# Quantised cross-attention: turned weights, queries and keys copied from PSUM as 32-bit words, all by ScalarE

### What is the reference?

```python
def _fq_sym(x, axis):
    s = jnp.max(jnp.abs(x), axis=axis, keepdims=True) / 127.0
    s = jnp.maximum(s, 1e-08)
    q = jnp.clip(jnp.round(x / s), -127.0, 127.0) * s
    return x + jax.lax.stop_gradient(q - x)

def _fq_unsigned(x, axis):
    s = jnp.max(x, axis=axis, keepdims=True) / 255.0
    s = jnp.maximum(s, 1e-08)
    q = jnp.clip(jnp.round(x / s), 0.0, 255.0) * s
    return x + jax.lax.stop_gradient(q - x)
...
q = _fq_sym(q, axis=-1)
k = _fq_sym(k, axis=-1)
v = _fq_sym(v, axis=2)
attn = jnp.einsum('bhqd,bhkd->bhqk', q, k)
attn = jax.nn.softmax(attn.astype(jnp.float32), axis=-1)
attn = _fq_unsigned(attn, axis=-1)
out = jnp.einsum('bhqk,bhkd->bhqd', attn, v)
out = jnp.transpose(out, (0, 2, 1, 3)).reshape(B, N, C)
return out @ Wp + bp
```

### What does the change do?

The turned weights, queries and keys are copied out of PSUM as 32-bit words (two bf16 to a word) instead of as bf16, and ScalarE makes all copies of the turned weights, where VectorE made those of units 1, 4, 7, 10 and 13. The first query copy and the first key copies of the stage, before the loop, stay as they were. `bank_bf(i)` is `bank[i].bitcast(BF16)`.

```diff
--- before.py
+++ after.py
@@ -2612,7 +2612,6 @@
         k_clear = sem("k_clear")
         qt_made, kt_made, qt_kept, kt_kept = (sem(n) for n in ("qt_made", "kt_made", "qt_kept", "kt_kept"))
 
-        t_kept_d = sem("t_kept_d")
         s_made, top_ready, bias_ready, exp_done, round_ready, t_made, t_kept, inv_ready, pv_made, pv_kept = (
             sem(n) for n in ("s_made", "top_ready", "bias_ready", "exp_done", "round_ready", "t_made", "t_kept",
                              "inv_ready", "pv_made", "pv_kept"))
@@ -2620,15 +2619,10 @@
             sem(n) for n in ("att_ready", "att_turned", "att_kept_a", "att_kept_d", "out_made", "y_part", "closed"))
 
         TURN_Q, TURN_K = 4, 6
-        ON_VECTOR = (1, 4, 7, 10, 13)
-
-        def wait_kept(eng, hp, u):
-
-            before = sum(v < u for v in ON_VECTOR)
-            if u in ON_VECTOR:
-                eng.wait_ge(t_kept_d, len(ON_VECTOR) * hp + (before + 1))
-            else:
-                eng.wait_ge(t_kept, (UNITS - len(ON_VECTOR)) * hp + (u - before + 1))
+
+        def words(t):
+
+            return t.bitcast(F32)
 
         def pairs_of(eng, pair):
 
@@ -2721,9 +2715,9 @@
                 def turn_probs(hp, u, first=False):
                     pe.wait_ge(round_ready, UNITS * hp + (u + 1))
                     if u > 1:
-                        wait_kept(pe, hp, u - 2)
+                        pe.wait_ge(t_kept, UNITS * hp + (u - 1))
                     elif not first:
-                        wait_kept(pe, hp - 1, UNITS + u - 2)
+                        pe.wait_ge(t_kept, UNITS * hp + (u - 1))
                     for m in range(B):
                         mm = nc.tensor.transpose(core.bank_bf(4 + u % 2)[:, m * 128:(m + 1) * 128],
                                                  e_big[u % 2][:, m * 128:(m + 1) * 128], core.ident_bf[:])
@@ -2732,7 +2726,7 @@
                 def mix(hp, u, first=False, more=True):
 
                     p, j = u // B, u % B
-                    wait_kept(pe, hp, u)
+                    pe.wait_ge(t_kept, UNITS * hp + (u + 1))
                     if j == 0 and p == 0 and not first:
                         pe.wait_ge(pv_kept, 2 * hp - 1)
                     if j == 0 and p == 1:
@@ -2817,12 +2811,12 @@
             def _(act):
                 def keep_q(hp, s):
                     act.wait_ge(qt_made, hp + 1)
-                    nc.scalar.copy(q_t[s][:], core.bank_bf(7)).then_inc(qt_kept, 1)
+                    nc.scalar.copy(words(q_t[s][:]), bank[7]).then_inc(qt_kept, 1)
 
                 def keep_k(hp, s):
                     act.wait_ge(kt_made, hp + 1)
-                    nc.scalar.copy(k_own[s][0][0:HW], core.bank_bf(7)[0:HW])
-                    nc.scalar.copy(k_own[s][1][HW:2 * HW], core.bank_bf(7)[HW:2 * HW]).then_inc(kt_kept, 1)
+                    nc.scalar.copy(words(k_own[s][0][0:HW]), bank[7][0:HW])
+                    nc.scalar.copy(words(k_own[s][1][HW:2 * HW]), bank[7][HW:2 * HW]).then_inc(kt_kept, 1)
 
                 def exps(hp, u):
                     p, j = u // B, u % B
@@ -2834,7 +2828,7 @@
 
                 def keep_probs(hp, u):
                     act.wait_ge(t_made, UNITS * hp + (u + 1))
-                    nc.scalar.copy(e_t[u % 2][:].rearrange("p m n -> p (m n)"), core.bank_bf(4 + u % 2)).then_inc(t_kept, 1)
+                    nc.scalar.copy(words(e_t[u % 2][:].rearrange("p m n -> p (m n)")), bank[4 + u % 2]).then_inc(t_kept, 1)
 
                 def pair(hp, s, first, more):
                     for u in range(UNITS):
@@ -2842,8 +2836,7 @@
                             exps(hp, u + 1)
                         elif more:
                             exps(hp + 1, 0)
-                        if u not in ON_VECTOR:
-                            keep_probs(hp, u)
+                        keep_probs(hp, u)
                         if more and u == TURN_Q:
                             keep_q(hp + 1, 1 - s)
                         if more and u == TURN_K:
@@ -2938,10 +2931,6 @@
                     dve.wait_ge(exp_done, UNITS * hp + (u + 1))
                     vec.tensor_scalar(e_big[u % 2][:], e[u % 2][:], ROUND, -ROUND, ALU.add, ALU.add).then_inc(round_ready, 1)
 
-                def keep_probs(hp, u):
-                    dve.wait_ge(t_made, UNITS * hp + (u + 1))
-                    vec.tensor_copy(e_t[u % 2][:].rearrange("p m n -> p (m n)"), core.bank_bf(4 + u % 2)).then_inc(t_kept_d, 1)
-
                 def keep_mix(hp, p):
                     dve.wait_ge(pv_made, 2 * hp + (p + 1))
                     vec.tensor_copy(att[:, :, bass.ds(hp * 2 * D + p * D, D)],
```

### Where does the old version spend its time?

The page is one execution under the profiler, slowest core; times in us unless marked ns, Lnnn a source line. Parts: engine busy times, 40 slices in busy tenths (PEclk is TensorE's granted clock), DMA queues, the critical chain, the costliest instruction groups (busy, mean ns, idle before and its releaser), DMA issues. The chain is left out here.

```text
span 1812.3 us, 28768 instructions
## 1 busy us (share of the span) xinstructions
PE 1459.7 (81%) x10767; PEld 992.3 (55%) x10823; DVE 1102.7 (61%) x1838; ACT 835.3 (46%) x1703; POOL 513.1 (28%) x720
## 2 busy tenths in 40 slices
PE   6739999999986578979998869999997567676535
PEld 4427777778874233344444657777776344444323
DVE  4778888986425557546523233334335888888866
ACT  3336555664433245531101014434443788988734
POOL 1699999998801610000000000000001111111100
PEclk9869999998778679979999989999998898988867
DMA  3221333213110440033231420001000000000000
GB/s 91 76 50 27 77 83 82 56 34 85 31 36 15 59 64 11 2 113 102 82 101 50 145 81 25 30 23 35 23 26 18 1 2 1 0 0 0 1 0 24
DMA packets 88873, 79.80 MB, mean 44 GB/s; under 512 B 57311, under 2 KB 71775, under 8 KB 88559
## 3 DMA queue, kind: packets, MB, share of 16 engines
q1 hardware_dynamic: 88271, 78.07, 16.7%
q10 hardware_dynamic: 504, 0.41, 0.2%
HBM read 64.43 MB, written 7.47 MB: 40 GB/s over the span
## 5 line engine op out<-in xcount | busy, mean ns | idle before, releaser
L426 POOL TENSOR_TENSOR a_x_blocks<-a_x_blocks,a_xt_blocks 64x31 f32<-64x31 f32 (+15 forms) x248 | 198.1, 799 | 19.4
L421 POOL TENSOR_TENSOR a_xt_blocks<-a_l_blocks,a_x_blocks 64x31 f32<-64x31 f32 (+15 forms) x248 | 176.3, 711 | 64.0 <-DMA a_l_blocks<-delta_blocks 44.1
L2182 PE MATMUL psum<-c_xw,c_w_qkv 128*128 128x512 f32 x384 | 165.3, 593 | 0.0
L2830 ACT ACTIVATE e_e<-psum,e_bias,e_q_scale 128x1024 f32<-128x1024 f32 x128 | 154.6, 1208 | 22.6 <-POOL e_bias L2681 21.3
L2934 DVE TENSOR_REDUCE e_top<-psum 128x1 f32<-128x1024 f32 x128 | 156.2, 1221 | 10.0 <-PE psum L2716 8.7
L2672 POOL MEMSET e_k_own<- 64x1024 bf16 x4 | 3.8, 945 | 554.7 <-POOLq L62 554.5
L2716 PE MATMUL psum<-e_k_own,e_q_t 128*128 128x512 bf16 x215 | 79.1, 439 | 64.2 <-ACT e_e L2830 60.4
L2681 POOL TENSOR_SCALAR e_bias<-e_top,e_q_neg 128x1 f32<-128x1 f32 x128 | 53.2, 415 | 261.7 <-DVE e_top L2934 261.7
L2182 PEld LDWEIGHTS psum<-c_xw,c_w_qkv 128*128 128x128 f32 x384 | 72.8, 190 | 91.2 <-issue 90.9
L2728 PEld LDWEIGHTS psum<-ident_bf,e_e_big 128*128 128x128 bf16 x1024 | 66.6, 106 | 102.3 <-DVE e_e_big L2939 99.7
L2412 PE MATMUL psum<-x_chan,d_w_qkv 128*128 128x512 f32 x256 | 116.3, 598 | 0.0
(11 more groups left out here) (431 smaller groups left out, 3202.6 us busy)
## 6 DMA issues: line engine op xcount, KB each, us to landing
a_alpha<-delta_alpha SPq DMA_DIRECT2D x16, 512.0 KB, 5.2
c_mix<-expert_weights SPq DMA_DIRECT2D x16, 512.0 KB, 4.1
c_aw<-expert_weights SPq DMA_DIRECT2D x16, 512.0 KB, 3.9
c_w_qkv<-in_expert_qkv SPq DMA_DIRECT2D x16, 384.0 KB, 4.6
d_w_qkv<-in_heads_qkvo SPq DMA_DIRECT2D x16, 384.0 KB, 3.2
b_stack<-b_parts SPq DMA_DIRECT2D x90, 64.0 KB
a_w_qk<-in_delta_heads SPq DMA_DIRECT2D x8, 256.0 KB, 4.3
a_w_v<-in_delta_heads SPq DMA_DIRECT2D x8, 256.0 KB, 5.6
```

Of the source, the lines that this page charges most:

```text
L421: gp.tensor_tensor(outer[here, 0:below, 0:j + 1], l_blocks[here, j, j + 1:].unsqueeze(2).broadcast_to([LANES, below, j + 1]), x_blocks[her ...
L426: gp.tensor_tensor(x_blocks[here, j + 1:, 0:j + 1], x_blocks[here, j + 1:, 0:j + 1], outer[here, 0:below, 0:j + 1], ALU.subtract).then_inc ...
L2182: mm = nc.tensor.matmul(bank[2 * kind + half][:], w_slot[p][:, kind, ct, :], xw[p][:, ct, cols(half)], start=False, stop=True, skip_group_ ...
L2830: nc.scalar.activation(e[u % 2][:], psum[:, 2 * (u % 2) * BANK:(2 * (u % 2) + 2) * BANK], ACT.Exp, bias=bias[u % 2][:], scale=q_scale[:, b ...
```

### How long did it take before?

| | |
|---|---|
| time, median of 3 runs | 1801.89 us (1801.33 to 1802.82) |
| the profiled execution's own time | 1814.06 us |
| its span | 1812.3 us |
| TensorE busy | 1459.7 us (81%) |
| VectorE (DVE) busy | 1102.7 us (61%) |
| ScalarE (ACT) busy | 835.3 us (46%) |
| GpSimd (POOL) busy | 513.1 us (28%) |
| mean granted TensorE clock | 0.89 |

### What was expected?

The chain from an exponential to the one two units later was taken as the bound: sixteen units of 1.96 us plus 1.6 us make 33.0 us a pair instead of 36.7; eight pairs save 30 us, giving 1772 us, between 1758 and 1786.

### What happened to the run time?

The edit saved 1.1% of the run time.

The changed kernel took 1781.05 us (median of 4 runs, 1778.66 to 1785.48), the kernel before 1801.61 us in the same comparison: a ratio of 0.989, with a 95% interval of 0.9868 to 0.9911. It is 20.6 us faster. The profiled executions differ by more, 1812.3 against 1779.7 us of span, but 12.4 us of that lie ahead of this stage, where the two kernels are the same (the first exponential of the stage starts at 1414.68 and at 1402.29 us), so the stage is read by itself here. From its first to its last exponential it takes 294.5 us before and 271.7 us after.

The account below looks back on a forecast made before the run.

Parts of the forecast that it names:

- The copy would take at most 0.59 us: ScalarE's copies out of PSUM as 128x512 words: at most 0.59 us each instead of 1.01 us, 19 per pair of heads.
- The way to the other side: All copies on ScalarE, words as slow as bf16: 37.5 us a pair, 1808 us; chance of slower 0.03.
- Neither engine would set the pace: In the cross-attention loop ScalarE needs 1.7 us and VectorE 1.8 us a unit, both below the chain between exponentials.
- 1.96 us a unit: Cross-attention loop: 1.86 us a unit from the chain plus 0.1 us for long GpSimd biases; sixteen units are 31.4 us.
- the undisturbed chain: Exponential to the one two units later, via scores, maximum and bias, with ScalarE and VectorE free: 3.72 us.
- The query and key copies and the turns beside them, 1.6 us a pair: Work beside the sixteen units of each pair of heads, estimated to add 1.6 us to their 31.4 us.
- The sum: Cross-attention stage: a pair takes 33.0 us instead of 36.7 us; 8 pairs x 3.7 us is 30 us, so 1772 us.

### Why was the prediction right, and where its sum was off?

The forecast was 1772 us and faster; measured were 1781.05 us against 1801.61 us, faster by 20.6 us of the 29.6 us foreseen. The direction, the mechanism and the range hold; one term of the sum, the time of a unit set by the chain from one exponential to the next but one, was too small.

**The main cause.** The stage is 128 units one after another, each with an exponential (1.21 us) and a copy of the turned weights on ScalarE and a maximum (1.22 us) and a rounding (0.69 us) on VectorE. Before, ScalarE's copy of 128x1024 bf16 took 1.01 us, and five copies in sixteen ran on VectorE. As 32-bit words a copy takes 0.58 us. That makes ScalarE light enough to hold all sixteen, and VectorE is then free for the rounding that each unit waits for. The two parts don't add: the words alone, with the five copies left on VectorE, gave 11.2 us (1790.73 us); the move alone, with bf16 copies, gave nothing and was 0.3% slower (1808.50 us), with ScalarE busy for 216.6 of 220 us; both together gave 20.6 us. The move is worth about 9.7 us, but only once the words have made room on ScalarE.

**The copy would take at most 0.59 us: right.** Its median is 0.576 us. The kernel's own f32 copy of the same shape was the right row to read it from. In these rows it is the number of elements that counts and not their width. Ahead of the loop ScalarE copies queries as 128x512 bf16 out of PSUM, in the timeline of the changed kernel:

```profile
1397.09 0.59 ACT L2860 COPY e_q_t<-psum 128x512 bf16<-128x512 bf16 x1 [0.72 <-PE psum L2776]
```

That is 0.59 us as well, and the difference of 1024 and 512 elements, 1.012 - 0.576 us, is 0.85 ns an element. The Trainium skill, page "ScalarE: Activation LUTs", section "What ACT_TABLE_LOAD costs", gives one element a cycle whatever the type, 0.833 ns each; this case agrees. The Trainium skill, page "VectorE: DVE Perf Modes", in its section on the TRN2 errata, tells the trick itself, bf16 data read as 32-bit words to halve the element count, for VectorE; here it is ScalarE that gains by it, and no run here has VectorE copy words.

**The way to the other side.** The prediction named one way to come out slower: a word copy that takes as long as the bf16 copy, with all copies on ScalarE, 1808 us. The kernel with just that, bf16 copies on ScalarE alone, took 1808.50 us (1799.97 to 1811.51). ScalarE did fill up as described, but the closeness of the number is partly luck: 16 x 2.1 + 3 us are 36.6 us a pair of heads and not the 37.5 us that the sum went on with, and 36.6 us would have been no change at all.

**Neither engine would set the pace: right.** In the kernel after ScalarE is busy for 189.3 us and VectorE for 192.9 us of 220 us. That is 1.8 us a unit for both (104 and 105 units), where 1.7 and 1.8 us were estimated. With GpSimd's bias taken out of the chain and all else left, the same loop went from 2.14 to 1.90 us a unit, and the kernel to 1757.6 us.

**1.96 us a unit: the step that was too small.** The forecast took 1.86 us from one undisturbed passage of the chain from exponential to exponential and added 0.1 us for long biases. Where the clock is full, two units take 4.09 us, 2.045 us each. Every second bias of GpSimd starts just behind a rounding of VectorE and takes 0.64 us instead of 0.27 us. That is 0.37 us in two units, which is just the difference between 4.09 us and the 3.72 us of the undisturbed chain, so 0.185 us a unit should have been added. Sixteen are 32.7 us instead of 31.4 us. Long biases (over 0.5 us) went from 46 to 70 of 128, and GpSimd's busy time on them from 53.5 to 63.2 us. This is a price of the move: where VectorE made a copy out of PSUM behind the maximum, the bias beside that copy took 0.27 us (all 40 of them in the kernel before); with the copy gone, VectorE goes straight on to the rounding. The 3.72 us that the forecast started from were such a passage. In the kernel before, the bias that ends it ran beside a copy on VectorE:

```profile
1525.09 0.68 DVE L2943 COPY e_e_t<-psum 128x1024 bf16<-128x1024 bf16 x1
1525.27 0.27 POOL L2681 TENSOR_SCALAR e_bias<-e_top,e_q_neg 128x1 f32<-128x1 f32 x1 [2.09 <-DVE e_top L2934]
```

All 20 passages of two units under 3.85 us in the kernel before end in a bias beside such a copy. So the undisturbed chain was read where the very copies that the change takes off VectorE kept the bias short. The arithmetic and the held constant (below) speak for the hold; a kernel with the bias computed and never held was not run, so the 0.37 us are read from the traces and not isolated.

**That GpSimd is held by the rounding** is shown by the kernel in which it only sets a constant: 0.10 us alone, 0.58 us behind a rounding, ending 0.04 us behind the rounding's end. In the kernel after, the 51 biases that start inside a rounding, 0.01 to 0.19 us behind its start, take 0.64 to 0.81 us and all end 0.12 to 0.14 us behind its end. The Trainium skill, page "SBUF — State Buffer", section "Who interferes with whom", says that VectorE and GpSimd share a pair of SBUF ports, that a `tensor_scalar` of VectorE from SBUF to SBUF can take it, and that the other engine then blocks until the whole instruction is over, while a `tensor_reduce` never does. The traces agree, the maximum (a reduction out of PSUM) included: in the kernel after, a bias that was held from 1541.96 us ends at 1542.60 us, while a maximum runs from 1542.38 to 1543.60 us. The same section of the Trainium skill says that whoever issues first gets the pair for the whole instruction. That isn't what the rows show here, and they decide: 18 biases that started with a rounding or up to 0.06 us ahead of it were held as well, took 0.77 to 0.80 us, and ended 0.04 to 0.06 us behind its end. Cutting the rounding into two halves shortened the usual hold by no more than 0.02 us: the bias took 0.62 us and ended 0.04 us behind the second half.

**The query and key copies and the turns beside them, 1.6 us a pair: too large.** The copies of the weights are 2.113 us apart on average, 33.8 us for sixteen; 32.7 us are the steady steps, which leaves 1.1 us, in which stretches at the lower level of the clock are included. The 0.5 us too much here hid a part of the 1.3 us too little above.

**The sum.** Per pair 33.8 us were measured by the distance of the copies, against 33.0 us forecast, and 36.6 against 36.7 us for the kernel before. Over 8 pairs that is 22.4 us in the stage instead of 29.6 us. The rest of the miss, 1.8 us, is less than the spread of the runs (6.8 us in the kernel after).

**The clock isn't what paid.** The granted clock from 1440 to 1660 us rose from 0.89 to 0.95. At the lower level (1.2 GHz) the scores take 1.03 us instead of 0.60 us, and two units of the kernel after take 4.66 us instead of 4.09 us (exponentials at 1527.47 and 1532.13 us). But the gain is there without it. The steps from one exponential to the next in which all of TensorE's rows show the full level, the first eight of the stage left out, are 2.25 us long before (82 steps) and 2.08 us after (85 steps). That is an estimated 0.18 us x 128 = 23 us, as much as the whole stage gained. The other steps, 37 before and 34 after, went from 2.37 to 2.18 us.

**What stays open.** Why the granted clock rose, no run here shows. Nor is it explained in full why the rounding in halves came out at 1776.3 us, 4.8 us below the changed kernel.

### What carries over to other kernels?

ScalarE's copy cost by the element here (1.01 us for 1024 bf16, 0.58 us for the same bytes as 512 words): a bf16 tile that is only moved should be read and written as f32 words, and an f32 copy of half the elements, somewhere in the same trace, tells what it will take. Whether every pattern of bits comes through such a copy unchanged, these runs don't show. Moving work from a busy engine to another pays only after the other has been given room, so price the two parts together and not each by itself. When both engines have slack, take the next bound from the loop-carried chain, and count every small instruction on GpSimd in it at its held length (here 0.64 us instead of 0.27 us) if VectorE's next instruction is one like this rounding, from SBUF to SBUF. Don't read the undisturbed length of the chain from a passage that owes its quiet to the very work that the change moves away.

### What did the runs show of the hardware that was not expected?

An instruction of GpSimd that reads nothing was held by VectorE's rounding too, 0.58 us instead of 0.10 us, and ended 0.03 to 0.05 us behind it; a bias that reads and starts inside the rounding ended 0.12 to 0.14 us behind it. A bias that started with the rounding or up to 0.06 us ahead of it was held all the same, 0.77 us, and ended 0.04 to 0.06 us behind it.

Two roundings of 512 elements, one right behind the other, held a bias that started inside the first for 0.62 us, with an end 0.04 to 0.06 us behind the second. But six biases that started 0.02 to 0.06 us ahead of the first half took 0.51 to 0.54 us and ended 0.28 us ahead of the end of the second. These ends would fit a GpSimd that can do one access, its read or its write, in the gap between the halves; no run tests that.
